# Key and query parts copied from SBUF into the stacks without DRAM, weight columns by d then head, first scores ahead of the values

**Trace summary.** The page is one execution under the profiler, slowest core; times in us unless marked ns, Lnnn a source line. Parts: engine busy times, 40 slices in busy tenths (PEclk is TensorE's granted clock), DMA queues, the critical chain, the costliest instruction groups (busy, mean ns, idle before and its releaser), DMA issues.

```text
span 216.2 us, 3626 instructions
## 1 busy us (share of the span) xinstructions
PE 195.9 (91%) x1246; PEld 99.5 (46%) x1246; DVE 144.6 (67%) x439; ACT 107.0 (50%) x162; POOL 47.9 (22%) x80
## 2 busy tenths in 40 slices
PE   4997997779699978999999999999999999999983
PEld 1555694344245435544344523443544443565551
DVE  1787348988778896588867878879878880202232
ACT  2446640125656222376558375487332859365930
POOL 8122390502626240000120012100201001223220
PEclk9999999999999996799999999999999999999999
DMA  6794656741323305100000000000000000000112
GB/s 206 220 233 129 195 176 205 227 133 46 123 73 105 123 24 166 29 3 0 0 5 0 2 0 1 4 0 3 0 3 0 6 0 2 0 3 0 49 52 97
DMA packets 17380, 14.27 MB, mean 66 GB/s; under 512 B 4202, under 2 KB 17330, under 8 KB 17362
## 3 DMA queue, kind: packets, MB, share of 16 engines
q1 hardware_dynamic: 17362, 14.05, 21.2%
HBM read 9.71 MB, written 4.19 MB: 64 GB/s over the span
## 4 chain that ended last, share of the span: by engine, by line
PE 73%; DVE 15%; ACT 5%; issue 3%; POOL 2%; POOLq 0%; ACTq 0%; DVEq 0%
PE bank L1209 16%; PE bank L1095 15%; PE st L1188 13%; PE bank L1079 7%; PE bank L981 7%; DVE masked L908 6%; PE st L981 4%; DVE pm L906 3%; PE bank L1102 2%; PE bank L1173 2%; PE bank L987 2%; PE bank L1135 2%; PE st L987 1%; POOL xn_sb L613 1%; DVE rest L831 1%
## 5 line engine op out<-in xcount | busy, mean ns | idle before, releaser
L764 ACT ACTIVATE prob<-st 128x1024 f32<-128x1024 f32 (+3 forms) x96 | 73.7, 811 | 50.2 <-PE st L1188 50.0
L908 DVE CUSTOM_DVE_ANT_0 masked<-bank,causal 128x128 bf16<-128x128 f32 (+3 forms) x128 | 60.1, 485 | 8.1 <-PE bank L1095 6.7
L1095 PE MATMUL bank<-k_stack,q_stack 96*128 96x512 bf16 (+3 forms) x192 | 56.8, 338 | 7.8 <-DVE pm L908 3.9
L906 DVE TENSOR_REDUCE pm<-bank 128x1 f32<-128x512 f32 x64 | 44.1, 688 | 14.9 <-PE bank L1095 14.5
L621 POOL TENSOR_SCALAR_AFFINE_SELECT prob<-prob 128x512 f32<-128x512 f32 x32 | 20.4, 637 | 119.6 <-ACT prob L764 119.6
L1188 PE MATMUL st<-q_stack,k_stack 98*128 98x512 bf16 (+3 forms) x192 | 42.9, 326 | 0.1
L1095 PEld LDWEIGHTS bank<-k_stack,q_stack 96*128 96x128 bf16 x192 | 17.0, 97 | 55.3 <-DVE pm L908 31.9
L1209 PE MATMUL bank<-prob,v_aug 128*32 128x512 f32 (+3 forms) x400 | 40.7, 484 | 0.1
L1188 PEld LDWEIGHTS st<-q_stack,k_stack 98*128 98x128 bf16 x192 | 16.7, 98 | 11.2 <-ACT prob L764 2.2
L1079 PE MATMUL bank<-b_T,hmT 128*128 128x256 f32 x64 | 19.1, 420 | 0.2 <-ACT hmT L662 0.2
L981 PE MATMUL bank<-a_T,xnT 128*128 128x512 f32 x48 | 15.3, 435 | 0.1
(11 more groups left out here) (122 smaller groups left out, 182.1 us busy)
## 6 DMA issues: line engine op xcount, KB each, us to landing
stack_scratch<-parts SPq DMA_DIRECT2D x24, 128.0 KB, 2.2
k_stack<-stack_scratch SPq DMA_DIRECT2D x24, 128.0 KB, 2.6
q_stack<-stack_scratch SPq DMA_DIRECT2D x24, 128.0 KB, 2.7
x_sb<-in_L_attn_X SPq DMA_DIRECT2D x2, 512.0 KB, 4.3
out_dram<-x_sb SPq DMA_DIRECT2D x4, 256.0 KB, 2.1
prob<-in_L_ffn_A SPq DMA_DIRECT2D x1, 512.0 KB, 7.0
prob<-in_L_ffn_B SPq DMA_DIRECT2D x2, 256.0 KB, 7.7
prob<-in_L_attn_Wk SPq DMA_DIRECT2D x1, 256.0 KB, 5.1
```

The lines of the kernel that those rows point to most:

```text
L764: nc.scalar.activation(prob[:, s % NP, 2 * hp:2 * hp + 2, 0:w], st[hp][:, :, 0:w], ACT.Exp)\
L906: nc.vector.reduce_max(pm[:, u % 2, 0, h, b:b + 1], src[:, 0:w], AX.X).then_inc(mx_taken, 1)
L908: nc.vector.tensor_tensor_reduce(out=masked[:, i % 2, 0:w], in0=src[:, 0:w], in1=causal[:, HALF - w:HALF], scale=1.0, scalar=LOW, op0=ALU. ...
L1095: nc.tensor.matmul(mx_bank[i % 2][:, 0:w], stack["q"][0:KR, hh, qb * P:(qb + 1) * P], stack["k"][0:KR, hh, k0:k0 + w], start=True, stop=Tr ...
```

**Old kernel.**

| what | before |
|---|---|
| median time | 218.08 us |
| profiled execution, its time / its span | 217.95 us / 216.2 us |
| TensorE (PE) busy | 195.9 us (91%) |
| VectorE (DVE) busy | 144.6 us (67%) |
| ScalarE (ACT) busy | 107.0 us (50%) |
| score tiles for maxima, PE L1095 | 56.8 us |
| store of a part to DRAM, issue to landing | 2.2 us, 24 of 128 KB |
| copy from DRAM into the key stack, issue to landing | 2.6 us, 24 of 128 KB |
| TensorE clock in 82-84, 84-86, 86-88, 88-90 us | 0.63, 0.50, 0.50, 0.66 |
| TensorE busy in 80-82 us | 0.74 us of 2 |

**Reference program.**

```python
xn = layernorm(x)                                  # x: 1 x 1024 x 256, float32
Q = (xn @ Wq.T + bq).reshape(B, S, 16, 16) * scale # scale = 16 ** -0.25
K = (xn @ Wk.T + bk).reshape(B, S, 16, 16) * scale
V = (xn @ Wv.T + bv).reshape(B, S, 16, 16)
scores = where(causal, einsum('bqhd,bkhd->bhqk', Q, K), -inf)
attn = softmax(scores)
a = einsum('bhqk,bkhd->bqhd', attn, V).reshape(B, S, 256) @ Wo.T + bo
probs = softmax(xn @ Wr.T + br)                    # 8 experts, the best one of each row
h = einsum('nd,erd->ner', xn, A)
y = einsum('ner,eor->neo', h, B) / 64
out = x + a + y[best expert] * max(probs)
```

**Modification.** Each part goes from its SBUF tile directly into the stack, one copy for each place that it has there; the store to DRAM and the read from it are gone. So that a partition of the part already is (d, head), the transposes of Wk and Wq write their columns in that order, and the biases are loaded in the same order, by four small loads in place of two. The two rows of maxima go in one transfer in place of two. A part's buffer is free when its copies have landed. In the model of the order a stack counts as there 2.7 us after the tile's high part and rest, in place of 7.6 us; for late tiles the number stays 10.4 us.

```diff
-    STACK = 6000
+    EARLY_STACK, LATE_STACK = 2700, 10400
...
                 if kind == "kq":
-                    stack_at[i] = end + (STACK + 4400 if late_kq else STACK + 1600)
+                    stack_at[i] = end + (LATE_STACK if late_kq else EARLY_STACK)
...
     for a, b in ((0, 1), (2, 3)):
-        dma_jobs += [("put", (a, 0)), ("put", (b, 0)), ("put", (a, 1)), ("get", (a, 0)), ("put", (b, 1)),
-                     ("put", (a, 2)), ("put", (b, 2)), ("get", (b, 0)), ("get", (a, 1)), ("get", (b, 1)),
-                     ("get", (a, 2)), ("get", (b, 2))]
+        dma_jobs += [("part", (i, n)) for n in range(3) for i in (a, b)]
...
             elif what == "kq":
                 pool_jobs.append(("cut", i))
-                dma_jobs += [("put", (i, n)) for n in range(3)]
-                gets_due += [(i, n) for n in range(3)]
+                dma_jobs += [("part", (i, n)) for n in range(3)]
...
-            sp.dma_start(bias_k[:], bk.rearrange("(a p) -> p a", p=P), allow_slow_non_contiguous=True).then_inc(l_bkq, 16)
-            sp.dma_start(bias_q[:], bq.rearrange("(a p) -> p a", p=P), allow_slow_non_contiguous=True).then_inc(l_bkq, 16)
+            for a in range(C):
+                for to, b in ((bias_k, bk), (bias_q, bq)):
+                    sp.dma_start(to[:, a:a + 1], b[a * P:(a + 1) * P].rearrange("(h d) -> d h", d=DH),
+                                 allow_slow_non_contiguous=True).then_inc(l_bkq, 16)
...
-            def to_scratch(k):
-                i, n = k
-                sp.wait_ge(s_cut[i], n + 1)
-                sp.dma_start(scratch[i, n].rearrange("h d n -> (h d) n"), parts[:, i % NPT, n, :])\
-                  .then_inc(s_scr[i][n], 16)
-
             def to_stack(k):
                 i, n = k
                 w, c, j = kq_items[i]
-                sp.wait_ge(s_scr[i][n], 16)
+                sp.wait_ge(s_cut[i], n + 1)
                 for s in range(PARTS):
                     if PART_OF[w][s] == n:
                         sp.dma_start(stack[w][s:KR:PARTS, c * 8:c * 8 + 8, j * HALF:(j + 1) * HALF],
-                                     scratch[i, n].rearrange("h d n -> d h n")).then_inc(s_stack[i], 16)
+                                     parts[:, i % NPT, n, :]).then_inc(s_stack[i][n], 16)
...
-                for k in range(2):
-                    sp.dma_start(stack["q"][KR + k:KR + k + 1, g * G:g * G + G, j * HALF:(j + 1) * HALF],
-                                 mrow[k * G:(k + 1) * G, u % 2, :]).then_inc(m_there[u], 16)
+                sp.dma_start(stack["q"][KR:MR, g * G:g * G + G, j * HALF:(j + 1) * HALF],
+                             mrow[:, u % 2, :]).then_inc(m_there[u], 16)
...
                 if i >= NPT:
-                    act.wait_ge(s_scr[i - NPT][0], 16)
+                    act.wait_ge(s_stack[i - NPT][0], 16 * COPIES[0])
...
+                    dst = fill(f)
+                    for c in range(C):
+                        for a in range(C):
+                            columns = dst[:, (c * C + a) * P:(c * C + a + 1) * P].rearrange("p (d h) -> p h d", d=DH)
+                            last = nc.tensor.transpose(columns, w_raw[what][:, a, c * P:(c + 1) * P], ident[:])
+                    last.then_inc(filled, 1)
```

More of the change, by code:

```diff
@@ L46, in layer_kernel @@
     PART_OF = {"q": (0, 1, 2, 0, 1, 0), "k": (0, 0, 0, 1, 1, 2)}
+    COPIES = (3, 2, 1)
     VW = 32
@@ L273, in layer_kernel @@
                  or (w == "fill" and at_fill[k[0]] >= N_PRE)]
-    gets_due = []
     dve_jobs = [("stats", (0,)), ("norm_x", (0,))]
@@ L280, in layer_kernel @@
     dma_jobs = []
-    def get_due():
-        while gets_due:
-            dma_jobs.append(("get", gets_due.pop(0)))
     for a, b in ((0, 1), (2, 3)):
-        dma_jobs += [("put", (a, 0)), ("put", (b, 0)), ("put", (a, 1)), ("get", (a, 0)), ("put", (b, 1)),
-                     ("put", (a, 2)), ("put", (b, 2)), ("get", (b, 0)), ("get", (a, 1)), ("get", (b, 1)),
-                     ("get", (a, 2)), ("get", (b, 2))]
+        dma_jobs += [("part", (i, n)) for n in range(3) for i in (a, b)]
     for w, k in pe_jobs:
@@ L293, in layer_kernel @@
             what, i = k[0]
-            if at_fill[k[0]] >= N_PRE:
-                get_due()
             if what == "kq" and i < EARLY:
@@ L318, in layer_kernel @@
         elif w == "mx":
-            if any(i == g[0] for i in stacks_of(mx_tiles[k[0]][0]) for g in gets_due):
-                get_due()
             dve_jobs.append((w, k))
@@ L463, in halves @@
             return [x[:].rearrange("p c n -> p (c n)") for x in w_T[what]]
-        scratch = nc.dram_tensor("stack_scratch", (2 * C * 2, 3, H // C, DH, HALF), BF16, kind="Internal").ap()
         l_x = [sem(f"l_x{j}") for j in range(2)]
@@ L500, in layer_kernel @@
         s_norm = sem("s_norm")
-        s_scr = [[sem(f"s_scr{i}_{n}") for n in range(3)] for i in range(8)]
-        s_stack = [sem(f"s_stack{i}") for i in range(8)]
+        s_stack = [[sem(f"s_stack{i}_{n}") for n in range(3)] for i in range(8)]
         s_lm = sem("s_lm")
@@ L570, in maximum_rows @@
                 sp.wait_ge(m_row, u + 1)
-                for k in range(2):
-                    sp.dma_start(stack["q"][KR + k:KR + k + 1, g * G:g * G + G, j * HALF:(j + 1) * HALF],
-                                 mrow[k * G:(k + 1) * G, u % 2, :]).then_inc(m_there[u], 16)
+                sp.dma_start(stack["q"][KR:MR, g * G:g * G + G, j * HALF:(j + 1) * HALF],
+                             mrow[:, u % 2, :]).then_inc(m_there[u], 16)
             for what, i in dma_jobs:
-                {"put": to_scratch, "get": to_stack, "m": maximum_rows}[what](i)
+                {"part": to_stack, "m": maximum_rows}[what](i)
             for k in range(2 * NQ):
@@ L627, in low_part @@
                 if i >= NPT:
-                    pool.wait_ge(s_scr[i - NPT][2], 16)
+                    pool.wait_ge(s_stack[i - NPT][2], 16 * COPIES[2])
                 nc.gpsimd.tensor_tensor(parts[:, i % NPT, 2, :], rest[:, i % 2, :], parts[:, i % NPT, 1, :],
@@ L639, in cut @@
                 pool.wait_ge(s_rest[i], 1)
-                pool.wait_ge(s_scr[i - NPT][1], 16)
+                pool.wait_ge(s_stack[i - NPT][1], 16 * COPIES[1])
                 nc.gpsimd.tensor_copy(parts[:, i % NPT, 1, :], rest[:, i % 2, :]).then_inc(s_cut[i], 1)
@@ L682, in middle_part @@
                 if i >= NPT:
-                    act.wait_ge(s_scr[i - NPT][1], 16)
+                    act.wait_ge(s_stack[i - NPT][1], 16 * COPIES[1])
                 nc.scalar.copy(parts[:, i % NPT, 1, :], rest[:, i % 2, :]).then_inc(s_cut[i], 1)
@@ L699, in maximum_rows @@
                 if u >= 2:
-                    act.wait_ge(m_there[u - 2], 32)
+                    act.wait_ge(m_there[u - 2], 16)
                 nc.scalar.copy(mrow[:, u % 2, :], misc[0:2 * G, 0:HALF // 2].bitcast(BF16)).then_inc(m_row, 1)
@@ L797, in biases @@
             def biases():
-                dve.wait_ge(l_bkq, 32)
+                dve.wait_ge(l_bkq, 32 * C)
                 nc.vector.tensor_scalar_mul(half_bias["k"][:], bias_k[:], SCALE)
@@ L837, in low_part @@
                 if i >= NPT:
-                    dve.wait_ge(s_scr[i - NPT][2], 16)
+                    dve.wait_ge(s_stack[i - NPT][2], 16 * COPIES[2])
                 nc.vector.tensor_tensor(parts[:, i % NPT, 2, :], rest[:, i % 2, :], parts[:, i % NPT, 1, :],
@@ L998, in do_fill @@
                 what, i = f
-                if what in ("wk", "wq", "wv", "wo"):
+                if what in ("wk", "wq"):
                     pe.wait_ge(l_w[what], 16)
@@ L1002, in do_fill @@
                         pe.wait_ge(s_ident, 1)
+                    dst = fill(f)
[4 more added lines that the diff above has]
+                    last.then_inc(filled, 1)
+                elif what in ("wv", "wo"):
+                    pe.wait_ge(l_w[what], 16)
                     turn(f, [(w_raw[what][:, a, c * P:(c + 1) * P], P) for c in range(C) for a in range(C)])
@@ L1091, in mx @@
                 if i == 0 or mx_tiles[i - 1][0] != u:
-                    for n in stacks_of(u):
-                        pe.wait_ge(s_stack[n], 16 * PARTS)
+                    for item in stacks_of(u):
+                        for n in range(3):
+                            pe.wait_ge(s_stack[item][n], 16 * COPIES[n])
                 hh = g * G + h
@@ L1182, in scores @@
                 if s == first_step[u] and hp == 0:
-                    pe.wait_ge(m_there[u], 32)
+                    pe.wait_ge(m_there[u], 16)
                 if s >= 1:
```

**After the run.** New time over old: 0.9843, so faster.

The changed kernel took 216.40 us (median of 20 runs, 214.62 to 220.58), the kernel before, beside it, 219.88 us (20 runs, 217.93 to 221.2). The ratio is 0.9843 (95% interval 0.9809 to 0.9876): faster by 1.6%.

A forecast was written before the change was run, and what follows sets the result against it. VectorE's row maxima, then TensorE, were taken to set the end; the gain was bounded by TensorE's 7.05 us of idle time over 26 to 60 us, of which 5 was taken, giving 213.0 us, range 208.5 to 217.2 us.

The forecast's parts named there:

- What sets the end: VectorE's row maxima, later TensorE, busy 88.6 of 90 us from 110 to 200 us; an earlier lead should last.
- When the stacks land: First key and query tiles: 12 copies without the DRAM leg, 13.8 + 12 x 0.62 is 21.2, landed near 24 us.
- its way to slower: Score tiles reach TensorE before their stacks land, hold it 2 to 3 us, clock drops again: near 221 us; slower 0.11.
- The failed step: First unit's maxima fit VectorE's idle time (4.0 us in 26 to 33 us), ahead of values and expert choice.
- The clock: TensorE's drop between 82 and 90 us, about 3.4 us lost after a gap, may go or move, widening the range.
- Bias loads and permuted columns: Two added bias loads delay later loads about 1 us, on no wait setting the end; permuted weight columns cost nothing worth counting.

**Why the prediction was right in its direction, and where its size failed.**

The prediction was 213.0 us, 5 us less than before, within 208.5 to 217.2 us. The changed kernel took 216.4 us, at the slow end of that range: 3.5 us less than the kernel before beside it, 2.0 us less beside the experiments (216.1 against 218.1 us) and 1.9 us less among runs of one mean clock of TensorE (0.980 to 0.983).

The measured cause is the pair, short way and new order: the score tiles ahead of the values, which only the direct copies make possible. With the copies direct and the old order the kernel took 217.9 us, against 218.1 us before; with the new order and the copies still through DRAM 228.2 us; with both 216.1 us on the same chip. How the gain divides depends on the clock: at 0.980 to 0.983 the direct copies alone are worth 0.2 us and the order 1.7 us, at the highest clocks the copies about 1.5 us (215.2 us in three runs at 0.997, against 216.7 us before in four at 1.000) and the order some 0.5 us more (214.7 us in five runs at 0.992).

The way to the gain was not the predicted one, so the right direction owes something to luck. Two profiles of the changed kernel were taken, the first at a mean clock of 0.968, the second at 0.988. In the second, TensorE's idle time is 20.1 us, against 20.3 us before; what fell is its busy time, 194.1 against 195.9 us, because the clock stayed up at 82 to 90 us (a loss of 3.4 us gone there, and one of 1.7 us new at 36 to 48 us). In the first, idle time fell to 18.7 us, but busy time rose to 198.4 us.

- **What sets the end.** The prediction had VectorE's maxima in front, and TensorE, full from 110 us, behind. That held: from the moment at which ScalarE copies the fourth unit's row of maxima (108.65 us before, 106.67 us in the second profile after) to the end of the span it is 107.5 us in either.
- **When the stacks land.** Forecast: last copy issued at 21.2 us, landed near 24, "some 8 us sooner"; by the prediction's own two landings, 30.9 and 24 us, that is 7 us. It was issued at 21.1 to 21.5 us, but landed at about 25.4, since it took 4.0 to 4.3 us where the last copy before took 2.9 us and landed at 30.7: 5.3 us sooner. The DMA engines were 0.75 to 0.83 busy from 16 to 26 us, 0.49 before. TensorE stood 1.75 to 2.06 us for it, part of the price that the prediction had named as its way to slower.
- **The failed step: that the first unit's maxima fit into VectorE's idle time ahead of the values, so that 5 of TensorE's 7 us of idle time are won.** Some of them ran there, but other work left. TensorE's wait and the tiles put ahead pushed the router's logits (29.5 us in place of 27.95) and the values back, and VectorE idled 3.2 us for the logits. From 16 to 36 us it did 11.7 us of work before, and 12.2 and 11.7 us in the two profiles after, where the prediction counted on filling 4.0 us of idle time between 26 and 33 us alone. TensorE's idle time from 26 to 60 us fell from 7.05 us to 3.1 and 4.0 us, but that from 16 to 26 us rose from 1.3 to 3.1 and 3.4 us. So the first tile's lead of 6.5 us was gone at the first unit's row of maxima already (46.6 us before, 47.2 and 46.9 us after), and at the third unit's (82.3 us before, 83.1 and 82.9 us after). The clock is not the whole reason: with idle matmuls in two gaps, and a full clock up to 46 us, the first row came at 46.0 us. With some 3 us of other TensorE work put ahead of the first two score tiles, TensorE did not stand for a stack, VectorE did 13.1 us of work in that stretch, the first row came at 45.1 us, the third at 81.8 us, and the kernel took 215.35 us in the median of six runs, 0.7 us less than the changed kernel, though not clear of the spread.
- **The clock.** The prediction left the drop at 82 to 90 us in the range, at a loss of 3.4 us. From the third unit's row to the fourth the kernel took 26.4 us with it and 23.8 us without, a price of 2.6 us; the changed kernel has it in one of its two profiles. The times of the kernel before suggest less: its four runs at a mean clock of 1.000 lie 1.4 us below those at 0.980 to 0.983. The changed kernel also has a new drop at 38 to 46 us, after gaps of TensorE, but that one is nearly free: losses of 1.7 and 3.4 us there left the third row 0.2 us apart, while a loss of 3.5 us at 48 to 76 us, with direct copies and the old order, made the same row 3.3 us later than before. That the change pays at one mean clock because its losses lie where TensorE waits for VectorE anyhow is argued from these rows and not shown by a run that fixes the clock.
- **Bias loads and permuted columns.** Held as costing next to nothing: with them and the old order the first tile runs 0.3 us later (32.4 against 32.1 us), and the time is that of before within 0.2 us at one clock. In the changed kernel TensorE's work at 18 us starts 0.1 to 0.5 us later than before (17.75 and 18.11 in place of 17.62 us).

The Trainium skill, "TensorE: Matmul & The Clock Gate", section "What's actually happening", gives the array's clock two levels, 1.2 and 2.4 GHz. The traces agree: windows inside a drop show 0.50, those outside 1.00, and values between stand at its ends.

Open is what decides whether a drop comes, how often each comes in the runs that were not profiled, and so how much of the 1.6% is a lead in the work and how much is where the clock fell.

**What to carry to other kernels.**

When work is moved ahead in an engine's queue, check at what time its input lands in the traffic of that moment, not in the median, and put it just behind: 3 us of other work ahead of the first tile seemed better here than 2 us of standing (215.35 against 216.09 us, within the spread of the runs). Idle time of an engine is only filled if what fed it before still comes when it did; count its busy time up to a fixed moment before and after. And compare runs at one granted clock, and at a second one, before a difference of 1% is given a cause.

**What the runs showed of the hardware that was not expected.**

- A transfer of 128 KB inside SBUF lands in 2.5 to 2.7 us in the median, no sooner than the copy from DRAM did (2.6 to 2.7 us). While the DMA engines were 0.75 to 0.83 busy, from 16 to 26 us, the last two into the query stack took 4.0 to 4.6 us. What the short way saves is the store to DRAM ahead of the copy (2.2 us in the median), not time in the copy.
- With idle matmuls in two gaps of TensorE the clock stayed full there, and it fell after the next unfilled gap: the drop of 38 to 46 us stood at 46 to 52 us (one profile). With the score tiles put ahead and the copies still through DRAM, after a wait of 6.9 us up to 30.4 us, the clock stood at 0.54 in the window from 28 to 32 us and at 0.61 from 32 to 36 us.
